# A four-layer graph network: the first layer's two edge passes rewritten as one gather pass with a chunked running-maximum softmax

## The chip, the cores and the metric

The kernel runs on one core of a Trainium2 chip. The metric is device time in microseconds (us), the median of three runs. A second source is one profiled execution, whose instructions, waits and transfers are all recorded.

## What is computed

There are 6250 nodes with 128 features and 100000 edges, sorted by destination node. Four layers follow each other, each with a normalisation in front (`_layernorm`, then a clamp at zero). Layer 0, the one that is rewritten, is attention over the edges that end in the same node, with 4 heads of 32 features:

```
q, k, v = (h @ Wq.T), (h @ Wk.T), (h @ Wv.T)          # each reshaped to (N, 4, 32)
scores = einsum('ehd,ehd->eh', q[src], k[dst]) * 32 ** -0.5
mx  = segment_max(scores, dst);  ex = exp(scores - mx[dst])
den = segment_sum(ex, dst);      a  = ex / den[dst]
ft  = segment_sum(v[src] * a[:, :, None], dst)
x   = x + (ft.reshape(N, 128) @ Wscale.T).reshape(N, 4, 128).sum(axis=1) + h
```

Layers 1 to 3 gather one row of a table for every edge, by the edge's source (and its type), sum the rows by destination, and do small dense work on the nodes. They are not changed.

## The kernel before

**Tiles.** Nodes are held in 49 tiles of 128 and edges in 784 tiles of 128 (`EDGE_TILES`). Because the edges are sorted, an edge tile mostly ends in one node tile, its window. A window's turn to the next lies inside some edge tile, and 48 extra tiles (`EXTRA`) treat those edges a second time, against the next window; 784 + 48 = 832 is `STEPS`. A one-hot matrix built from the edge's destination (compared with 0 to 127) turns sums by destination into a product on TensorE.

**Engines.** Each engine runs its own program, and semaphores order them. GpSimd (POOL) issues the gathers: one indirect DMA for each edge tile, 128 rows, straight code, into a ring of 8 slots (`gather`, L757 to L767). VectorE is DVE, ScalarE is ACT, TensorE is PE, SyncE is SP, which issues plain DMAs. A helper `staged` writes hardware loops in which several stages run at different distances; `link` makes DVE wait for its own last instruction.

**Layer 0 before** goes over the edges twice, with a stage between:

- Preparation, and `d0` (L446 to L451, L877, L1068): q and v of the nodes are written to a table `qv_d` in DRAM, 1 KB a row; k stays in SBUF as `K`.
- The score pass. For each edge tile POOL gathers a row of q and v (L766). DVE builds the one-hot (`build`, L453); PE turns it (L1090); ACT copies it out (L891); PE multiplies it with `K` of the window (L1095); DVE multiplies the result with q (`times`, L469) and sums by head (`total`, L474) into `SW`. SP writes the v half of the ring to DRAM, `v_d` (`save`, L1293), and ACT keeps some q rows (L905) for the 48 extra tiles, which run after the pass, followed by `fold` (L488).
- The softmax, with all scores in SBUF: copies and transposes into rows of 3200 scores (`ST`), four scans over them on DVE for the maximum of each node (L516 to L541), an exponential (L915), transposes back.
- The sum pass. SP loads v back (`load`, L1306), POOL multiplies it with the weights (`weigh`, L801), ACT and DVE build one-hots (L933, L939, L594), PE sums by destination (`a0_step`, L1134), DVE adds PE's result to the sums of the window (`add`, L559), alternately in `SUMS` and `odd_sums`. The two are added (L601), the 48 extra tiles follow (L1143, L569), ACT copies the extra one-hots to `onehot_x` for the later layers (L959), and DVE prepares the denominators (L606 to L608).

The window of a tile is a number in SBUF; DVE and PE read a batch of them into registers (`windows`, L345 and L1033) to address `K` and `SUMS`.

Of the kernel before, what the change touches and what calls it, by code (L numbers as in the profile page):

```python
# [24 lines left out]
P = 128  # L25
N, E, F = 6250, 100000, 128
HEADS, HDIM = 4, 32
RELS = 8
# [17 lines left out]
GROUPS = P // HEADS  # L46
BLOCKS = -(-EDGE_TILES // GROUPS)
ROW = BLOCKS * P
MID = -(-BLOCKS // 4)

BANKS = 4
D0_BANKS = (0, 1, 6, 7)
AHEAD = 4
VB, VSLOTS = 4, 4
VRING = VB * VSLOTS
UNROLL = 2 * VRING
MBATCH = EDGE_TILES // VB
XB = 3
# [83 lines left out]
def graph_layers(nc, x, src, dst, rel, weight1, Wq, Wk, Wv, Wscale, W1, b1, W2, gate2, W3, out):  # L142
    ctx = ExitStack()
    with ctx:
# [9 lines left out]
        def dram(name, shape, dt=F32):  # L154
# [3 lines left out]
        win_d = dram("win_d", (EDGE_TILES + 1,), I32)  # L158
        tile_d = dram("tile_d", (2, EXTRA), I32)
        rows_d = dram("rows_d", (EDGE_TILES, 4 * P))  # L160
        dst_d = dram("dst_d", (GROUPS * ROW + 2,), I32)
        qv_d = dram("qv_d", (NPAD, 2 * F))
        v_d = dram("v_d", (P, EDGE_TILES, F))
# [6 lines left out]
        H = sb("H", [P, NODE_TILES, F])  # L170
        SUMS = sb("SUMS", [P, NODE_TILES, ACCW])
        big = sb("big", [P, 2 * ROW])
        rows = sb("rows", [P, NODE_TILES * ACCW])
        col = sb("col", [P, 2, STEPS])
        row_of = sb("row_of", [P, 2, EDGE_TILES], I32)
        SW = sb("SW", [P, STEPS, HEADS + 1])
        ring = sb("ring", [P, RING, 2 * F])
        onehot = sb("onehot", [P, RING, P])
        onehotT = sb("onehotT", [P, BANKS, P])
        prod = sb("prod", [P, 2, F])  # L180
        hs = sb("hs", [P, TILES, F])
        hT = sb("hT", [P, TILES, F])
        wraw = sb("wraw", [P, 4, F])
        wsraw = sb("wsraw", [P, HEADS, F])
# [3 lines left out]
        w2 = sb("w2", [P, RELS, F])  # L188
        w3 = sb("w3", [P, RELS, F])
# [21 lines left out]
        carry = sb("carry", [P, 4])  # L211
        crow = sb("crow", [1, 4, P + 1])
        gate = sb("gate", [P, TILES, 2, RELS])
        minus1 = sb("minus1", [1, 4], I32)

        K = big[:, 0:NODE_TILES * F].rearrange("p (t f) -> p t f", f=F)
        ST = big[:, 0:ROW]
        FT = big[:, ROW:2 * ROW]
        RI = rows[:, 0:CHUNKS * 3 * P].bitcast(I32).rearrange("p (c k i) -> p c k i", c=CHUNKS, k=3)
        R = big[:, 0:CHUNKS * 4 * P].rearrange("p (c k i) -> p c k i", c=CHUNKS, k=4)  # L220
        spare = rows[:, CHUNKS * 3 * P:CHUNKS * 3 * P + 3 * (EDGE_TILES + 1)].rearrange("p (k e) -> p k e", k=3)
        keep_q = SUMS[:].rearrange("p t f -> p (t f)")[:, 0:NODE_TILES * F].rearrange("p (t f) -> p t f", f=F)
        keep_g = rows[:, 0:NODE_TILES * (F + 1)].rearrange("p (t f) -> p t f", f=F + 1)
        winb_i = spare[:, 0, :].bitcast(I32)
        winb = spare[:, 1, :]
        below = spare[:, 2, :]
        Tst = rows[:, 0:NODE_TILES * (F + 1)].rearrange("p (t f) -> p t f", f=F + 1)
        drow = rows[:, 0:ROW + 2].bitcast(I32)
        MT = rows[:, 0:ROW]
        pen = rows[:, ROW + 2:2 * ROW + 3]  # L230

        onehot_x0 = H[:]
# [7 lines left out]
        vw = big[:, 0:VRING * ACCW].rearrange("p (r f) -> p r f", f=ACCW)  # L240
        odd_sums = rows[:].rearrange("p (t f) -> p t f", f=ACCW)
        onehot_v = big[:, VRING * ACCW:VRING * (ACCW + P)].rearrange("p (r f) -> p r f", f=P)
        vin = ring[:].rearrange("p r (two f) -> p (r two) f", two=2)
        qv_out = rows[:, ROW + 2:ROW + 2 + TILES * 2 * F].rearrange("p (k f) -> p k f", k=TILES)
# [9 lines left out]
        s_scratch = sem("s_scratch")  # L254
# [3 lines left out]
        ROOTS = (1, 4, 5, 6)  # L258
        pe_prep = sem("pe_prep")
        s_dst = sem("s_dst")  # L260
# [7 lines left out]
        s_mid_pe = sem("s_mid_pe")  # L268
        s_mid_cp = sem("s_mid_cp")
        s_fold = sem("s_fold")  # L270
        s_kept = sem("s_kept")
        s_weights = sem("s_weights")
        s_spread = sem("s_spread")
# [6 lines left out]
        q0 = dict(rows=sems("q0_rows", RING), onehot=sem("q0_onehot"), turned=sem("q0_turned"),  # L280
                  copied=sem("q0_copied"), kexp=sem("q0_kexp"), prod=sem("q0_prod"), score=sem("q0_score"),
                  saved=sems("q0_saved", RING))


        a0 = dict(loaded=sems("a0_loaded", VSLOTS), vw=sem("a0_vw"), wcol=sem("a0_wcol"), onehot=sem("a0_onehot"),
                  distance=sem("a0_distance"), onehot_act=sem("a0_onehot_act"), summed=sem("a0_summed"),
                  added=sem("a0_added"))

# [1076 lines left out]
```

## Time and profile before

| | |
|---|---|
| median of three runs (lowest to highest) | 4988.9 us (4984.91 to 4989.86) |
| the profiled execution, its own time | 4992.93 us |
| its span, first to last instruction | 4991.0 us |
| busy: POOL, PE, DVE, ACT | 3340.8, 3295.6, 2547.4, 1598.6 us |
| mean granted clock of TensorE, share of full speed | 0.566 |

The profiled execution takes 2 us more than its span, and 4 us more than the median. Busy shares are averages over stages with different limits, so the profile is read by stage. Layer 0 takes about the first 1700 us.

### The profile page before, as it was taken

How to read it: one execution, taken by the hardware profiler on the slowest of the kernel's cores; microseconds unless marked ns; L12 is line 12 of the kernel's file. 1: busy time of each engine (PE TensorE's matmuls, PEld its weight loads, DVE VectorE, ACT ScalarE, POOL GpSimd, SP SyncE). 2: the span in 40 equal slices, each digit the busy share in tenths (PEclk: the TensorE clock that was granted, in tenths of full speed). 3: DMA queues.
4: the chain of work that ended last, by engine and by line, in shares of the span. 5: the costliest groups of instructions: out<-in, count | busy, mean ns of one | idle time of the engine just before them, and what ended most of it. 6: DMA issues, size and time to landing. Idle time of an engine off the chain costs nothing.

```text
span 4991.0 us, 89268 instructions
## 1 busy us (share of the span) xinstructions
PE 3295.6 (66%) x10374; PEld 2228.6 (45%) x10375; DVE 2547.4 (51%) x9195; ACT 1598.6 (32%) x5477; POOL 3340.8 (67%) x3509
## 2 busy tenths in 40 slices
PE   4777777774776466666666866666666766666666
PEld 3555555553666334443444444344434344443444
DVE  5555555557887544444445644444445544444444
ACT  3333333332665222222224622222222422222221
POOL 2777777772555477777776077777776277777775
PEclk7555555556888555555556955555555855555555
DMA  5555555551444222222221522222221522222222
GB/s 134 149 157 157 157 157 157 157 153 32 138 136 122 51 53 53 53 53 53 53 53 28 208 53 53 52 53 53 53 52 44 211 53 53 53 52 53 53 53 66
DMA packets 307072, 439.07 MB, mean 88 GB/s; under 512 B 71513, under 2 KB 204033, under 8 KB 306866
## 3 DMA queue, kind: packets, MB, share of 16 engines
q0 software_dynamic: 112944, 257.60, 20.6%
q1 hardware_dynamic: 194050, 180.73, 12.1%
q14 instruction: 66, 0.54, 0.0%
q8 instruction: 12, 0.20, 0.0%
HBM read 320.41 MB, written 117.64 MB: 88 GB/s over the span
## 4 chain that ended last, share of the span: by engine, by line
DMA 33%; PE 26%; issue 14%; POOL 13%; DVE 7%; DVEq 3%; ACT 1%; ACTq 1%; SPq 1%; POOLq 0%
DMA ring<-t_d,row_of 23%; PE ps L1186 16%; POOL ring L766 12%; DMA ring<-qv_d,row_of 8%; PE ps L1134 4%; DVE SUMS L559 3%; PE ps L1212 2%; PE ps L1213 2%; DVEq L346 1%; DMA v_d<-ring 1%; PE ps L1143 1%; DVEq L559 1%; ACT SUMS L905 1%; ACTq L897 1%; DVEq L347 0%
## 5 line engine op out<-in xcount | busy, mean ns | idle before, releaser
L766 POOL DMA_INDIRECT ring<-t_d,row_of x2352 | 2224.6, 946 | 868.4 <-issue 390.9
L1186 PE MATMUL ps<-ring,onehot 128*128 128x128 f32 (+1 forms) x4704 | 1854.5, 498 | 1149.4 <-DVE SUMS L559 597.0
L1186 PEld LDWEIGHTS ps<-ring,onehot 128*128 128x128 f32 x4704 | 1178.6, 311 | 1826.3 <-DVE SUMS L559 986.6
L559 DVE TENSOR_TENSOR SUMS<-SUMS,ps 128x128 f32 (+2 forms) x2744 | 793.2, 289 | 1422.6 <-PE ps L1186 1350.8
L905 ACT ACTIVATE rows<-ring 128x128 f32 (+1 forms) x2352 | 730.4, 311 | 2255.2 <-DMA ring<-t_d,row_of 2255.1
L433 DVE TENSOR_SCALAR onehot<-iota_row,col 128x128 f32<-128x128 f32 x3136 | 968.5, 309 | 365.4 <-PE ps L1186 348.2
L766 POOL DMA_INDIRECT ring<-qv_d,row_of x784 | 748.6, 955 | 244.1 <-issue 174.8
L1095 PE MATMUL ps<-big,onehotT 128*128 (+1 forms) x1664 | 609.3, 469 | 19.6 <-DVE prod L469 12.6
L1090 PE MATMUL ps<-ident,onehot 128*128 128x128 f32 x784 | 363.7, 464 | 224.2 <-DVE onehot L433 218.4
L469 DVE TENSOR_TENSOR prod<-ring,ps 128x128 f32<-128x128 f32 x784 | 225.6, 288 | 427.2 <-DMA ring<-qv_d,row_of 414.6
L1095 PEld LDWEIGHTS ps<-big,onehotT 128*128 128x128 f32 x1664 | 411.8, 307 | 69.6 <-issue 32.2
L905 ACT ACTIVATE SUMS<-ring 128x128 f32 x784 | 242.6, 309 | 519.0 <-DMA ring<-qv_d,row_of 518.7
L801 POOL TENSOR_TENSOR big<-ring,SW 128x512 f32<-128x512 f32 (+1 forms) x212 | 236.1, 1127 | 171.0 <-PE ps L1134 151.9
L1134 PE MATMUL ps<-big 128*128 128x133 f32 x1568 | 270.7, 336 | 100.9 <-DVE SUMS L559 93.9
L1090 PEld LDWEIGHTS ps<-ident,onehot 128*128 128x128 f32 x784 | 143.1, 183 | 416.0 <-DVE onehot L433 404.3
L1134 PEld LDWEIGHTS ps<-big 128*128 128x128 f32 x1568 | 246.6, 232 | 125.1 <-DVE SUMS L559 115.4
L891 ACT ACTIVATE onehotT<-ps 128x128 f32<-128x128 f32 x832 | 218.0, 263 | 125.5 <-PE ps L1095 78.1
L474 DVE TENSOR_REDUCE SW<-prod 128x128 f32 (+1 forms) x832 | 232.7, 280 | 0.0
L933 ACT ACTIVATE big<-iota_row,col 128x128 f32<-128x128 f32 x392 | 134.1, 389 | 0.0
L594 DVE TENSOR_TENSOR big<-iota_row,col 128x256 f32<-128x256 f32 x196 | 131.4, 671 | 0.1
L748 POOL TENSOR_TENSOR X<-X,hs 128x128 f32 (+1 forms) x98 | 44.7, 458 | 111.0 <-ACT hs L864 110.4
L559 DVE TENSOR_TENSOR rows<-rows,ps 128x133 f32 x392 | 113.7, 290 | 0.2 <-PE ps L1134 0.2
(176 smaller groups left out, 1690.9 us busy)
## 6 DMA issues: line engine op xcount, KB each, us to landing
v_d<-ring SPq DMA_DIRECT2D x784, 64.0 KB
ring<-v_d SPq DMA_DIRECT2D x196, 256.0 KB, 2.8
t_d<-rows SPq DMA_DIRECT2D x98, 512.0 KB, 2.6
ring<-t_d,row_of POOLq DMA_INDIRECT x2352, 2.5
ring<-qv_d,row_of POOLq DMA_INDIRECT x784, 2.9
qv_d<-rows SPq DMA_DIRECT2D x49, 128.0 KB, 1.7
ring<-v_d SPq DMA_DIRECT2D x48, 64.0 KB, 1.9
t_d<-rows SPq DMA_DIRECT2D x3, 838.5 KB, 15.0
```

Of the source, the lines that this page charges most:

```text
L433: return v.tensor_scalar(where, iota_row[:], col[:, 0, bass.ds(step, 1)], col[:, 1, bass.ds(step, 1)] if weighted else None, ALU.is_equal, ...
L469: v.tensor_tensor(prod[:, k % 2, :], rows_of(k, r, *at), ps[4 + k % BANKS][:, 0:F], ALU.mult).then_inc(q0["prod"], 1)
L474: v.tensor_reduce(SW[:, bass.ds(s + base, 1), 0:HEADS], prod[:, k % 2, :].rearrange("p (a h d) -> p a h d", a=1, h=HEADS), AX.X, ALU.add). ...
L559: v.tensor_tensor(to[:, at, 0:width], to[:, at, 0:width], ps[k % RING][:, 0:width].rearrange("p (a f) -> p a f", a=1), ALU.add).then_inc(g ...
L766: g.indirect_dma_start(ring[:, k, 0:width], None, table, bass.IndirectOffsetOnAxis(ap=row_of[:, kind, s:s + 1], axis=0)).then_inc(q["rows" ...
L801: g.tensor_tensor(vw[:, j * VB:j * VB + n, 0:F].rearrange("p s (h d) -> p s h d", h=HEADS), vin[:, j * VB:j * VB + n, :].rearrange("p s (h ...
L891: a.activation(onehotT[:, k % BANKS, :], ps[k % BANKS][:, 0:P], ACT.Copy).then_inc(q0["copied"], 1)
L905: a.activation(where[:, bass.ds(at, 1), 0:width], ring[:, k, 0:width].rearrange("p (a f) -> p a f", a=1), ACT.Copy).then_inc(done, 1)
L1090: t.transpose(ps[k % BANKS][:, 0:P], hot, ident[:]).then_inc(q0["turned"], 1)
L1095: t.matmul(ps[4 + k % BANKS][:, 0:F], onehotT[:, k % BANKS, :], K[:, bass.ds(w[0] if w else s + 1, 1), :].rearrange("p a f -> p (a f)"), s ...
L1134: t.matmul(ps[k % RING][:, 0:ACCW], onehot_v[:, k, :], vw[:, k, :], start=True, stop=True).then_inc(a0["summed"], 1)
L1186: t.matmul(ps[k][:, 0:width], onehot[:, k, :], ring[:, k, 0:width], start=True, stop=True).then_inc(g["summed"], 1)
```

## The change

Only layer 0 and its preparation are rewritten. The new unit is a quad of four edge tiles. All 832 steps (extra tiles included, at their place in the order) make 208 quads; 8 quads make a chunk, 26 in all. One loop, written out in straight code on every engine, does the following for quad i in step s = i, and for the older quad b = s - 10 at the same time:

- POOL gathers the rows of q and v of four tiles into `held`, 14 quads deep, which replaces the ring; v stays there, so nothing is saved to DRAM and loaded back. A gather waits until `times` of quad i - 4 and `weigh` of quad i - 14 are done.
- SP loads the destinations of the quad's edges, relative to the window, repeated to all 128 partitions (`relB`, 256 KB). DVE compares them with the partition's number (`make_hotT`, 128 x 512), which gives the turned one-hot without a product or a copy.
- PE multiplies it with `K` (`expand`, four products); DVE does `times` and `total` for the whole quad.
- After every eighth quad the chunk's scores are turned, and the running maximum of each node is found within the chunk by scans (`row_max`, `turns`, `below_max`), with the value carried from the chunk before. If a chunk raises a maximum of a node that had begun earlier, the sums so far of the one window are lowered by a factor (`lower`).
- For quad b: DVE weighs v (`weigh`, moved from POOL), ACT builds four upright one-hots (`make_hot`) and the weight columns (`columns`), PE sums (`value`), DVE adds into `SUMS` (`add0`, four).

The windows are no longer sent through DRAM: the preparation computes them with counts on DVE and two products on PE, then gathers the edge rows into the order of the 832 steps (seven indirect DMAs). The loads of x and the weights move from SP's queue to ACT's; those of the last layers' weights to after the loop. The copy of the extra one-hots (L959) is replaced by building them on DVE ahead of layer 1's pass.

```diff
@@ VectorE: the new loop (helpers below it)
+            v.wait_ge(s_zeroed, 1)
+            make_hotT(0)
+            for s in range(QUADS + LAG + 1):
+                i, b, a, c, step = s, s - LAG, s - LAG - 1, s // SCAN - 1, s % SCAN
+                adds = [lambda k=k: add0(a * QUAD + k) for k in range(QUAD)] if 0 <= a < QUADS else [lambda: None] * QUAD
+                if 0 <= a < QUADS and a % 4 == 0:
+                    near_windows(a)
+                if i < QUADS:
+                    times(i)
+                adds[0]()
+                if i + 1 < QUADS:
+                    make_hotT(i + 1)
+                adds[1]()
+                if step == 0 and 0 <= c < SCANS:
+                    row_max(c)
+                if step == 1 and 0 <= c < SCANS:
+                    below_max(c)
+                if i < QUADS:
+                    total(i)
+                adds[2]()
+                if 0 <= b < QUADS:
+                    weigh(b)
+                adds[3]()
+                if step == SCAN - 2 and i < QUADS:
+                    segments(s // SCAN)
+                if step == 0 and 0 <= c < SCANS:
+                    turns(c)
+                if 0 < b < QUADS and b % SCAN == 0:
+                    if b % 4 == 0 and b * QUAD not in at_win:
+                        near_windows(b)
+                    lower(b // SCAN)
...
+            def make_hotT(i):
+                v.wait_ge(q0["spread"][i % 2], 16 * (i // 2 + 1))
+                at_least(v, q0["kexp"], i - 1)
+                v.tensor_scalar(hotT[:, i % 2, :], relB[:, i % 2, :], iota_col[:, 0:1], None, ALU.is_equal).then_inc(q0["hot"], 1)
+            def row_max(c):
+                v.wait_ge(sm["turned"], c + 1)
+                at_least(v, sm["turned_w"], c)
+                link(v.tensor_tensor_scan(run[:], pen[:, 0:P], ps[6][:, 0:P], LOWEST, ALU.add, ALU.max))
+                link(v.tensor_tensor_scan(top[:, ::-1], pen[:, 1:P + 1][:, ::-1], run[:, ::-1], LOWEST, ALU.add, ALU.max), f"row{c}")
+            def turns(c):
...
+                v.wait_ge(sm["entered"], 2 * (c + 1))
...
+                link(v.tensor_tensor_scan(turn_f[:], turn_p[:, 0:n], vals, LOWEST, ALU.add, ALU.max))
+                link(v.tensor_tensor_scan(best[:, ::-1], turn_p[:, 1:n + 1][:, ::-1], turn_f[:, ::-1], LOWEST, ALU.add, ALU.max))
+                link(v.tensor_tensor(drop[:], turn_v[:, :, 0], turn_m[:, :, 0], ALU.subtract))
+                link(v.tensor_copy(turn_v[:, :, 0], turn_m[:, :, TURNS - 1]), f"turns{c}")
+            def weigh(i):
+                c, j = i // SCAN, i % SCAN
+                v.wait_ge(sm["weights"], c + 1)
+                at_least(v, a0["summed"], QUAD * (i - 1))
+                v.tensor_tensor(vw[:, i % 2, :, 0:F].rearrange("p j (h d) -> p j h d", h=HEADS),
+                                held[:, tiles4(i), F:2 * F].rearrange("p j (h d) -> p j h d", h=HEADS),
+                                weight[:, c % 2, j * QUAD:(j + 1) * QUAD, :].unsqueeze(3).to_broadcast([P, QUAD, HEADS, HDIM]),
+                                ALU.mult).then_inc(a0["weighed"], 1)
+            def near_windows(i):
+                n = min(4, QUADS - i) * QUAD
...
+                v.reg_load(regs, win0[0:1, i * QUAD:i * QUAD + n])
@@ GpSimd
-            gather(q0, qv_d[:, :], 2 * F, 0, [q0["prod"], s_kept], q0["saved"])
+            for i in range(QUADS):
+                at_least(g, q0["prod"], i - NEAR + 1)
+                at_least(g, a0["weighed"], i - HOLD + 1)
+                for k in range(QUAD):
+                    t = i * QUAD + k
+                    g.indirect_dma_start(held[:, t % (HOLD * QUAD), :], None, qv_d[:, :],
+                                         bass.IndirectOffsetOnAxis(ap=src_of[:, t:t + 1], axis=0)).then_inc(q0["rows"][i % NEAR], 16)
...
-            weigh(MBATCH, VB)
@@ ScalarE
+            def make_hot(i):
+                k = i % 2
+                at_least(a, a0["summed"], QUAD * (i - 1))
+                for j in range(QUAD):
+                    a.activation(hot0[:, k, j, :], iota_row[:], ACT.Abs, scale=-1.0,
+                                 bias=rel_of[:, i * QUAD + j:i * QUAD + j + 1]).then_inc(a0["distance"], 1)
+                a.wait_ge(a0["distance"], QUAD * (i + 1))
+                a.activation(hot0[:, k], hot0[:, k], ACT.Relu, scale=-1.0, bias=ones[:, 0:1]).then_inc(a0["onehot"], 1)
@@ TensorE
+            for s in range(QUADS + LAG):
+                i, b, c, step = s, s - LAG, s // SCAN - 1, s % SCAN
+                if step == 1 and 0 <= c < SCANS:
+                    turn_back(c)
+                if i + 1 < QUADS:
+                    expand(i + 1)
+                if step == 0 and 0 <= c < SCANS:
+                    turn_row(c)
+                if step == SCAN - 1 and i < QUADS:
+                    turn_scores(s // SCAN)
+                if step == 1 and 0 <= c < SCANS:
+                    turn_weights(c)
+                if 0 < b < QUADS and b % SCAN == 0:
+                    spread_drop(b // SCAN)
+                if 0 <= b < QUADS:
+                    value(b)
@@ SyncE
-            staged(sp, EDGE_TILES, RING, [(0, save)])
...
-            staged(sp, MBATCH, VSLOTS, [(0, load)])
+            for i in range(QUADS):
...
+                at_least(sp, q0["hot"], i - 1)
+                sp.dma_start(relB[:, i % 2, :], bass.AP(rel_d.tensor, i * QUAD * P, [[0, P], [1, QUAD * P]])).then_inc(q0["spread"][i % 2], 16)
```

The functions that the loops call and that are not shown: `segments` (four small instructions on DVE, linked), `below_max` (one copy and three 128 x 128 instructions, linked), `lower` (two small instructions, linked); on ACT `enter` (two copies of 256 elements from one partition), `split` (one such copy), `weights_of` (exponential, and a copy after PE's transpose); on PE `turn_row` (four transposes of one column), `turn_back` (two products of one column).

## Rows read from the trace of the kernel before

**Rows 1.** Busy time by stretch: length, then PE, PEld, DVE, ACT, POOL, PEclk, DMA.
```profile
127.40:1115.00 987.60, 766.02 (x2355) 532.19 (x2356) 547.74 (x2347) 379.65 (x1565) 748.56 (x784) 0.50 0.56 156
1228.00:1633.00 405.00, 290.72 (x1664) 264.39 (x1664) 319.87 (x998) 237.33 (x848) 236.12 (x212) 0.83 0.47 132
```
**Rows 2.** The gathers by source line (min/median/max ns), then one in the timeline.
```profile
L766 POOL DMA_INDIRECT ring<-qv_d,row_of x784: 942/949/5195, 127.4 to 1113.9; - x196
...
132.87 0.94 POOL L766 DMA_INDIRECT ring<-qv_d,row_of  x1 [0.30 <-issue]
```
**Rows 3.** Waits in the score pass: total us, times, longest.
```profile
DVE prod L469 <- DMA ring<-qv_d,row_of: 410.8, 748, 1.4
```
**Rows 4.** Timeline, where layer 0's edge work ends.
```profile
1635.93 0.24 DVE L608 SCALAR_TENSOR_TENSOR dtmp<-SUMS 128x49 f32<-128x49 f32 x1
```
**Rows 5.** Groups by line and shape on DVE: busy us, mean ns.
```profile
L684 DVE TENSOR_TENSOR rows<-ps,gate 128x512 f32<-128x512 f32 x49 | 33.9, 691 | 6.2 <-PE ps L1213 3.9 <-issue 0.8
L373 DVE TENSOR_SCALAR rows<-rows,next_col 48x784 f32<-48x784 f32 x1 | 0.6, 620 | 0.0
L375 DVE TENSOR_REDUCE fewf<-rows 48x1 f32<-48x784 f32 x1 | 1.0, 961 | 0.0
L381 DVE TENSOR_TENSOR rows<-rows 1x784 f32<-1x784 f32 x1 | 1.0, 965 | 0.0
L559 DVE TENSOR_TENSOR rows<-rows,ps 128x133 f32 x392 | 113.7, 290 | 0.2 <-PE ps L1134 0.2
L523 DVE TENSOR_TENSOR_SCAN crow<-crow 1x128 f32<-1x128 f32 x1 | 0.4, 411 | 0.0
L516 DVE TENSOR_TENSOR_SCAN big<-rows,big 128x3200 f32<-128x3200 f32 x1 | 6.8, 6824 | 0.0
```
**Rows 6.** The chain, where DVE's sequencer loads 16 registers, until its next instruction.
```profile
1138.96 1.11 DVEq L350
...
1141.01 0.06 DVEq L469
```
**Rows 7.** Timeline, four 128-column products (x8 instructions) at either clock.
```profile
1640.82 2.08 PE L1167 MATMUL ps<-wsT,ring 128*128 128x128 f32 x8 [1.22 <-ACT ring L970]
...
1647.63 1.06 PE L1167 MATMUL ps<-wsT,ring 128*128 128x128 f32 x8
```
**Rows 8.** Groups by line and shape on ACT.
```profile
L933 ACT ACTIVATE big<-iota_row,col 128x128 f32<-128x128 f32 x392 | 134.1, 389 | 0.0
L939 ACT ACTIVATE big<-big,SW 128x256 f32<-128x256 f32 x196 | 96.4, 493 | 0.0
L872 ACT ACTIVATE row_of<-ps 128x256 int32<-128x256 f32 x6 | 1.8, 400 | 0.0
```
**Rows 9.** DMA issues: count, KB, median us to landing.
```profile
ring<-v_d SPq DMA_DIRECT2D x196, 256.0 KB, 2.8
...
ring<-qv_d,row_of POOLq DMA_INDIRECT x784, 2.9
```
**Rows 10.** Timeline, a load repeated to 128 partitions, and DVE waiting for it and the next.
```profile
44.23 0.35 SPq L1268 DMA_DIRECT2D rows<-win_d  x1
...
49.36 0.57 DVE L372 CAST rows<-rows 128x785 f32<-128x785 int32 x1 [13.98 <-DMA win<-win_d]
```
**Rows 11.** Timeline, POOL's first gather and DVE's instructions at that time.
```profile
127.37 5.20 POOL L766 DMA_INDIRECT ring<-qv_d,row_of  x1 [5.16 <-DMA qv_d<-rows]
...
127.09 3.49 DVE L499 TENSOR_TENSOR rows<-rows 128x3201 f32<-128x3201 int32 x1 [2.60 <-DMA qv_d<-rows]
130.62 1.83 DVE L500 TENSOR_SCALAR rows<-rows 128x3201 f32<-128x3201 f32 x1
132.48 1.07 DVE L433 TENSOR_SCALAR onehot<-iota_row,col 128x128 f32<-128x128 f32 x5
```
**Rows 12.** Timeline of the preparation: statistics of x, and the first work of `d0`.
```profile
25.46 9.92 DVE L368 BATCH_NORM_STATS2 stats<-X 128x6 f32<-128x128 f32 x49 [9.76 <-DMA X<-in_x]
...
70.97 1.65 ACT L864 ACTIVATE hs<-X,shift,rstd 128x128 f32<-128x128 f32 x4 [0.85 <-DVE shift L419]
```

More of the change, by code:

```diff
@@ new lines, in times, with total @@
+            def times(i):
+                v.wait_ge(q0["kexp"], i + 1)
+                v.wait_ge(q0["rows"][i % NEAR], 16 * QUAD * (i // NEAR + 1))
+                at_least(v, q0["score"], i - 1)
+                v.tensor_tensor(prod[:, i % 2, :].rearrange("p (j f) -> p j f", j=QUAD), held[:, tiles4(i), 0:F],
+                                ps[i % 2][:].rearrange("p (j f) -> p j f", j=QUAD), ALU.mult).then_inc(q0["prod"], 1)
+            def total(i):
+                c, j = i // SCAN, i % SCAN
+                v.wait_ge(q0["prod"], i + 1)
+                if j == 0:
+                    at_least(v, sm["turned"], c - 1)
+                v.tensor_reduce(score[:, c % 2, :, j * QUAD:(j + 1) * QUAD].rearrange("p h j -> p j h"),
+                                prod[:, i % 2, :].rearrange("p (j h d) -> p j h d", j=QUAD, h=HEADS),
+                                AX.X, ALU.add).then_inc(q0["score"], 1)
@@ L554, in body, with add @@
+            def add(width, g):
                 def body(s, k, r, w):
@@ new lines, in columns, with enter @@
+            def columns(i):
+                c, j = i // SCAN, i % SCAN
+                at_least(a, a0["summed"], QUAD * (i - 1))
+                a.activation(vw[:, i % 2, :, F:F + HEADS], weight[:, c % 2, j * QUAD:(j + 1) * QUAD, :],
+                             ACT.Copy).then_inc(a0["wcol"], 1)
+            def enter(c):
+                a.wait_ge(sm["row"], c + 1)
+                if c:
+                    a.wait_ge(dve_step, mark[f"turns{c - 1}"])
+                for where, kind in ((turn_v[:, :, 1:TURNS], 0), (turn_p[:, 0:HEADS * TURNS].rearrange(
+                        "a (h e) -> a h e", h=HEADS)[:, :, 1:TURNS], 1)):
+                    a.activation(where.rearrange("a h (g j) -> a h g j", j=2),
+                                 ps[7][0:1, kind * 2 * P:(kind + 1) * 2 * P].rearrange("a (j h g) -> a h g j", j=2, h=HEADS),
+                                 ACT.Copy).then_inc(sm["entered"], 1)
@@ new lines, in turn_back, with turn_weights, spread_drop @@
+            def turn_back(c):
+                t.wait_ge(sm["split"], c + 1)
+                for j in range(2):
+                    ins = t.matmul(ps[6][:, P + j:P + j + 1], turn_f[0:1, j * P:(j + 1) * P], ones[0:1, 0:1], start=True, stop=True)
+                ins.then_inc(sm["back"], 1)
+            def turn_weights(c):
+                t.wait_ge(sm["exp"], c + 1)
+                t.transpose(ps[7][:, 0:P], run[:], ident[:]).then_inc(sm["turned_w"], 1)
+            def spread_drop(c):
+                i = c * SCAN
+                t.wait_ge(a0["onehot"], i + 1)
+                t.matmul(ps[6][:, 132:132 + HEADS], hot0[0:1, i % 2, 0, :], drop[:], start=True, stop=True).then_inc(sm["drop"], 1)
@@ L1274, in _ @@
[L1274 to L1281 removed]
+            sp.wait_ge(dve_step, mark["pairs"])
+            nfull = (CHUNKS - 1) * P
```

728 lines of the change are left out of this document (346 added, 382 removed).

## The prediction

> **What bounds the kernel now.** I read busy time by stretch first [rows 1]. Layer 0 has two long stretches. The score pass, 987.6 us, has POOL busy for 748.6 us; the sum pass, 405 us, has PE, DVE, ACT and POOL at 58 to 79% each, none of them full. The softmax and the extra tiles lie in the 113 us between.
>
> The gathers [rows 2] say what 748.6 us of POOL means. One indirect DMA takes 0.949 us and the next starts 0.30 us after it, with no other engine named. From the second gather (132.87) to the last (1113.9) are 782 steps in 981.0 us: 1.2545 us each. POOL is full at 76% busy. The other side of this is DVE's wait [rows 3]: 748 of 784 times `times` waited for the rows, 410.8 us in all. So the score pass costs its gathers, and whatever fits beside them is free. The sum pass, with no gathers in it, is paid in full: that is what the change can win.
>
> The stretch to compare runs from the first gather, 127.4, to the end of the denominators, 1635.93 + 0.24 = 1636.2 [rows 4]: 1508.8 us.
>
> **What the new loop needs per chunk** (8 quads, 32 gathers).
>
> POOL: 32 × 1.2545 = 40.1 us, if the gathers keep their pace. They are 832 now: the 48 extra tiles are gathered too, 48 × 1.2545 = 60 us that the old pass did not have.
>
> DVE, per quad, by shapes of the old trace [rows 5]: `times` 0.69 (128 x 512, one operand in PSUM); `make_hotT` 0.62 × 512/784 = 0.40, taken as 0.45 for its fixed part; `total` 0.96 × 512/784 = 0.63, taken as 0.68; `weigh` likewise 0.68; four adds 4 × 0.29 = 1.16. The sum is 3.66. Consecutive starts lie closer than this: in the group of five one-hots of 0.28 us that took 1.07 us together [rows 11], the step is 0.20, so some 0.06 to 0.08 of each instruction is hidden. Eight instructions give 3.66 - 0.46 = 3.2 us, 25.6 per chunk.
>
> Once per chunk DVE adds: `row_max`, two scans of 0.41; `turns`, two scans of 260 elements, 0.41 + 132 × 0.0021 = 0.69 each (slope from the 3200-element scan), and two instructions of some 0.16; `segments`, `below_max` and `lower`, ten of 0.16 to 0.29, 2.6 us; 16 links at about 0.04. Sum 5.8 us. The register loads: 16 registers took from 1138.96 to 1141.01, 2.05 us [rows 6]. `near_windows` comes twice per chunk and once more for `lower`: 6.15 us. DVE in all: 25.6 + 5.8 + 6.15 = 37.6 us of 40.1; without the overlap 41.3. DVE is as full as POOL, and which of them is first is the question of this prediction.
>
> PE: each quad has two groups of four products. A group takes 2.08 us at the granted half clock (1.2 GHz) and 1.06 at the full one [rows 7]. At half clock 16 groups are 33.3 us, with seven small jobs (about 0.4 each) and four loads of 8 registers 37 to 40; at full clock about 22. The clock was 0.50 in the score pass with PE 78% busy and 0.83 in the sum pass with 72% [rows 1], so I can't tell which the loop gets. Either fits, the first barely.
>
> ACT: four distances at 0.39, one clamp of 512 at most 2 × 0.49, the columns at most 0.3: 2.6 to 2.8 us per quad [rows 8], 23 per chunk with `enter`, `split` and exponentials. It has room.
>
> SP: `relB` of quad i is issued when `make_hotT(i - 2)` is done, some 9 us before it is needed. A 256 KB load landed in 2.8 us [rows 9]; a load repeated to 128 partitions, as this one is, was issued at 44.23 and used at 49.36, 5.1 us [rows 10]. Hidden by 4 us at least. The writes of v to DRAM go, so the transfer engines have no more to do than before.
>
> **The chunk's end.** The chain there is long: scores turned, `row_max`, four transposes, `enter`, `turns`, `split`, `turn_back`, `below_max`. DVE waits in it once or twice, about 1 us each, for PE and ACT; behind it wait `times` and the adds, and for these PE. With the loads it puts DVE some 2 to 3 us late after the first steps of a chunk. The gathers are not hurt by that: a gather waits for `times` three quads and for `weigh` of the same step back, 15 us minus the landing (2.9) [rows 9] and DVE's step (3.2), so 8 us of lateness are free, and DVE recovers in the six plainer steps.
>
> **POOL beside DVE.** One row is against the change. The first gather took 5.20 us instead of 0.95 and ended at 132.57, while DVE ran 3.49 us with two operands in SBUF and 1.83 us from SBUF to SBUF and ended at 132.45 [rows 11]. The next gather, from 132.87, overlapped the five one-hots of 0.28 us and took 0.94 [rows 2, 11]. So long DVE instructions held POOL and short ones did not; `make_hotT` (0.45) and `weigh` (0.68), two SBUF operands, lie between. Lower bound: nothing, as with one-hots. Upper bound: both hold a gather for their length, 1.13 us per quad, 235 us in all. If each only hits a single instant of a gather at random, (0.45² + 0.68²)/(2 × 1.2545) = 0.27 per quad. They are nearer in length to the one-hots, so I take 0.15, 208 × 0.15 = 31 us, and keep both ends.
>
> The Trainium skill ("SBUF — State Buffer", Who interferes with whom) says that DVE and GpSimd share one pair of SBUF ports as an exclusive lock: a DVE instruction in a two-port mode, or one with two SBUF inputs against a GpSimd instruction that reads SBUF, blocks the other fully for its length. By that, with every quad's two instructions in the way, the loop would be 235 us longer (an estimate by that page), against 31 by my reading of the rows; the first gather agrees with it, the gather beside the one-hots does not show it.
>
> **The end of the loop.** After the last landing (2.9) nothing is gathered, and the lag is paid: the last quad's step 3.2; the last chunk's chain, with its two scans, `turns` and `below_max` (0.8 + 1.7 + 1.1), seven PE and ACT hops of 0.4 to 1.0 and waits, about 9; eight quads of sums, one per ACT's 2.6, 21; the last products and adds 3. Together 36, bounds 28 to 46. The denominators cost 2.1 as before.
>
> New stretch: 832 × 1.2545 = 1043.7, + 31 + 2.9 + 36 + 2.1 = 1115.7. Against 1508.8: **-393**.
>
> **The rest.** Preparation: the trip of the windows through DRAM goes (DVE idle 13.98 us for it [rows 10]), but DVE gets about 40 linked instructions, counts and tables, of 0.2 to 1 us, and the statistics of x (9.92 us from 25.46 [rows 12]), which filled that idle time, come after them. `d0` started at 70.97. I add up some 38 us of DVE work behind the edges, plus waits for seven gathers and two groups of products: start at 61 to 75. `d0` loses 48 one-hots on DVE but PE and ACT are as long. I take -8, bounds -20 and +6. At the end ACT's copy of the one-hots (L959) goes; most of it ran beside other work, so I take -1.5, bounds 0 and -5. Building the one-hots on DVE instead (48 × 0.28 = 13 us) falls where layer 1's table is written and first gathered. Layers 1 to 3: nothing; their loops and gathers are the same.
>
> Sum: 4991.0 - 393 - 8 - 1.5 = 4588.5 span; the profiled execution's own time 4992.93 - 402.5 = 4590; by the median, 4988.9 - 402.5, **4586 us**.
>
> **Rivals.**
>
> 1. DVE's chain is the pace. It stands at 37.6 of 40.1; three stalls of 1 us at the chunk's end that aren't recovered, or POOL holding DVE up in `weigh` by 0.3, make 43 to 46. Then 26 × (43 - 40.1) = 75 to 26 × 5.9 = 153 in place of the 31: 4630 to 4708. For it: the loads and links are all in DVE's order. Against: 8 us of slack, and overlap counted only where rows show it. 22%.
> 2. POOL is held more than I take, each quad by 0.27 up to 1.13: 4586 - 31 + 55 = 4610, up to 4790. For it the first gather, against it the one-hots. The lower part lies in my forecast; beyond 4625: 10%.
> 3. PE stays at 1.2 GHz and its order with DVE costs 41 to 43 a chunk: 26 × 0.9 to 2.9, 4578 to 4630. It ends inside the same range; 5% as the sole pace beyond 4620.
> 4. Slower than before: `relB` becomes the pace. With two buffers a load has two steps. The gain of 402 and the 31 are lost if a chunk takes 40.1 + 433/26 = 56.8 us, 7.1 a step, so if a load takes over 13 us (two steps less `make_hotT` and its wait). The nearest rows are 2.8 and 5.1; a step between could only be reached by much worse contention with the gathers, whose transfers kept the engines 0.56 busy [rows 1]. At 14 us the time would be about 5000. 3%.
>
> No change (within 0.2%, about 10 us, what a measurement here can tell) would need the same by accident: 1%. My forecast, gathers as the pace with little stretch, 4545 to 4625: 57%. Better than 4545 (no stretch and a preparation 20 us shorter): 2%. Leaving out that 2%, the 4% that end near or above the old time, and the top of rivals 1 and 2, the range is **4545 to 4695**. Faster 0.96, same 0.01, slower 0.03.
>
> **What would show it.** Right: the gathers' pitch in the new loop is 1.25 to 1.30 and POOL names no long wait; layer 0's stretch is about 1115 us; DVE waits for rows in the plain steps and not in the first ones of a chunk; 36 us lie between last landing and denominators. Rival 1: POOL waits for `times` or `weigh` once a chunk, and DVE has no wait for rows. Rival 2: gathers of 1.1 to 1.6 us, no wait between. Rival 3: PE idle under 5% at clock 0.50. Rival 4: `make_hotT` waits for a DMA. Wrong altogether if `d0` starts after 80 us, or if layers 1 to 3 take other than their 3355 us.

## The result, and the profile of the changed kernel

The changed kernel takes 4592.24 us, median of 4 runs (4590.96 to 4594.18), against 4989.38 of the kernel before on the same chip: a ratio of 0.9206, 95% interval 0.919 to 0.9222. The forecast was 4586, the range put on record 4545 to 4695 (4545 to 4625 with the gathers as the pace). The profiled run has a span of 4591.3 us and an own time of 4593.09.

Read the stretches first, as in [rows 1]. The columns are the window, its length, busy time of PE, PEld, DVE, ACT and POOL, the granted clock, the DMA share and GB/s. The windows are the loop from first to last gather, the end of the loop, and what follows up to layer 1's scaled rows:

```profile
121.70:1190.60 1068.90, 702.88 (x3532) 628.58 (x3533) 763.64 (x2003) 461.92 (x1338) 815.68 (x832) 0.72 0.56 155
1190.60:1240.90 50.30, 27.59 (x108) 22.97 (x106) 25.88 (x77) 24.16 (x67) 0.30 (x1) 0.54 0.10 26
1240.90:1270.00 29.10, 19.26 (x147) 18.40 (x147) 21.89 (x76) 8.73 (x18) 12.91 (x14) 0.79 0.00 1
```

POOL is 76% busy in the loop, as in the old score pass. Again that is full, as the gathers' own view says (minimum, median and maximum in ns, start of the first and the last, and what ended the idle time before them, in us and times):

```profile
L860 POOL DMA_INDIRECT arena<-qv_d,src_of x832: 942/947/1349, 121.7 to 1189.7; - x167
its engine sat idle before it (us, times) until:
  issue: 221.5, 727
  DVE vw L570: 28.0, 92
  DMA qv_d<-arena: 4.4, 1
  DVE ring L516: 3.7, 12
```

The 28.0 us put down to `weigh` are 92 gaps of 0.30, the gap that stands before every gather with or without a name [rows 2]; the list of waits gives 0.3 as the longest. So no gather waited for a buffer. The median of 947 ns is the old one (949), and no gather takes the 5195 of the old first one any more. But the mean is not the median:

```profile
L860 POOL DMA_INDIRECT arena<-qv_d,src_of x832 | 816.0, 981 | 257.7 <-issue 221.5 <-DVE vw L570 28.0 <-DMA qv_d<-arena 4.4
```

The mean is 981: 151 of the 832 gathers are longer than 970. From 121.69 to 1189.75 are 831 steps: 1.2853 us each, against 1.2545 before.

The timelines of POOL and of DVE show what stands beside one of the long gathers:

```profile
504.26 0.95 POOL L860 DMA_INDIRECT arena<-qv_d,src_of  x1 [0.30 <-issue]
505.51 0.95 POOL L860 DMA_INDIRECT arena<-qv_d,src_of  x1 [0.30 <-issue]
506.76 1.31 POOL L860 DMA_INDIRECT arena<-qv_d,src_of  x1 [0.30 <-issue]
```
```profile
505.77 0.69 DVE L524 TENSOR_REDUCE score<-ring 128x16 f32<-128x512 f32 x1
506.37 0.29 DVE L589 TENSOR_TENSOR SUMS<-SUMS,ps 128x133 f32 x1
506.57 0.69 DVE L570 TENSOR_TENSOR vw<-arena,weight 128x512 f32<-128x512 f32 x1
```

`weigh` (L570, both operands in SBUF) ran from 506.57 to 507.26. The gather began under it, at 506.76, and ended at 508.07, 0.81 after it. In the gather of 505.51 `total` (L524) began, as long but with one operand, and the gather took 0.95. These lines alone don't set the two apart, as the one gather began under its DVE instruction and the other ahead of it. A count over the same trace, from 200 to 1190 us, does: of the gathers that began 0.1 to 0.5 us behind the start of a `weigh`, all 70 took longer than 0.97, and of those that began as far behind the start of a `total`, none of 80.

The end of the loop, the last gather on POOL and then DVE:

```profile
1189.75 1.16 POOL L860 DMA_INDIRECT arena<-qv_d,src_of  x1 [0.30 <-issue]
```
```profile
1196.80 0.69 DVE L516 TENSOR_TENSOR ring<-arena,ps 128x512 f32<-128x512 f32 x1 [5.20 <-DMA arena<-qv_d,src_of]
...
1240.89 0.36 DVE L675 SCALAR_TENSOR_TENSOR rden<-SUMS 128x196 f32<-128x196 f32 x1
1241.29 1.38 DVE L676 RECIPROCAL rden<-rden 128x196 f32<-128x196 f32 x1
1242.70 0.25 DVE L677 SCALAR_TENSOR_TENSOR dtmp<-SUMS 128x49 f32<-128x49 f32 x1
```

The last quad's rows are there at 1196.8, 5.9 us after the last gather left POOL (7.1 after it began); the sums are complete 44.1 us later. The stretch from the first gather to the end of the denominators is 1242.95 - 121.69 = 1121.3 us, for 1508.8.

The same POOL instruction, the clearing of the sums for layer 1, dates what follows, first before and then after:

```profile
1666.53 5.53 POOL L781 MEMSET SUMS<- 128x6517 f32 x1 [10.15 <-DVE dinv L632]
```
```profile
1270.00 5.54 POOL L867 MEMSET SUMS<- 128x6517 f32 x1 [9.69 <-DVE dinv L701]
```

It gives the sum of the change in the spans: first gather 5.7 us earlier (127.4 to 121.7), the stretch -387.5, from the denominators to this instruction 30.3 to 27.0, -3.3, and from there to the end 3324.5 to 3321.3, -3.2. Together -399.7, from 4991.0 to 4591.3.

### The profile page after: what moved, and what is told of

Its sections match the earlier page's. It is cut to its first block, busy times and chain, and to the rows that moved or that the text cites. A ratio compares the mean times of both kernels' runs of the same rounds, so it can differ in the third digit from the quotient of the medians.

```text
span 4591.3 us, 69252 instructions
## 1 busy us (share of the span) xinstructions
PE 2932.5 (64%) x9820; PEld 2053.5 (45%) x9820; DVE 2404.7 (52%) x7764; ACT 1444.4 (31%) x4416; POOL 3168.7 (69%) x3355
## 4 chain that ended last, share of the span: by engine, by line
PE 30%; DMA 29%; issue 15%; POOL 12%; DVE 10%; DVEq 3%; ACT 1%; SPq 0%; ACTq 0%; POOLq 0%
DMA ring<-t_d,row_of 25%; PE ps L1290 18%; POOL ring L845 7%; POOL arena L860 4%; DVE SUMS L641 3%; PE ps L1188 3%; DMA arena<-qv_d,src_of 3%; PE ps L1229 2%; PE ps L1317 2%; PE ps L1318 2%; DVE SUMS L589 2%; DVEq L581 1%; PE ps L1255 1%; DVEq L641 1%; DVE vw L570 0%
## 5 line engine op out<-in xcount | busy, mean ns | idle before, releaser
L1034 ACT ACTIVATE arena<-ring 128x128 f32 (+1 forms) x2352 | 730.3, 310 | 2251.3 <-DMA ring<-t_d,row_of 2249.7
L641 DVE TENSOR_TENSOR SUMS<-SUMS,ps 128x128 f32 (+1 forms) x2352 | 679.5, 289 | 1339.5 <-PE ps L1290 1336.9
L860 POOL DMA_INDIRECT arena<-qv_d,src_of x832 | 816.0, 981 | 257.7 <-issue 221.5
L474 DVE TENSOR_SCALAR onehot<-iota_row,col 128x128 f32<-128x128 f32 x2352 | 748.3, 319 | 350.5 <-PE ps L1290 342.0
L1188 PE MATMUL ps<-big,ring 128*128 x1664 | 353.1, 379 | 269.3 <-DVE ring L510 268.3
L1188 PEld LDWEIGHTS ps<-big,ring 128*128 128x128 f32 x1664 | 306.2, 276 | 302.9 <-issue 302.1
L1229 PE MATMUL ps<-vw,onehot 128*128 128x133 f32 x1664 | 348.7, 374 | 69.4 <-DVE SUMS L589 65.1
L962 ACT ACTIVATE onehot<-iota_row,rel_of 128x128 f32<-128x128 f32 x832 | 264.5, 389 | 375.3 <-PE ps L1229 375.3
L1229 PEld LDWEIGHTS ps<-vw,onehot 128*128 128x128 f32 x1664 | 312.1, 275 | 98.8 <-issue 74.3
L589 DVE TENSOR_TENSOR SUMS<-SUMS,ps 128x133 f32 x832 | 236.6, 284 | 26.1 <-PE ps L1229 19.9
L524 DVE TENSOR_REDUCE score<-ring 128x16 f32<-128x512 f32 x208 | 141.6, 681 | 1.8
L570 DVE TENSOR_TENSOR vw<-arena,weight 128x512 f32<-128x512 f32 x208 | 142.0, 683 | 0.2 <-issue 0.2
```

Of the source, the lines that this page charges most:

```text
L474: return v.tensor_scalar(where, iota_row[:], col[:, 0, bass.ds(step, 1)], col[:, 1, bass.ds(step, 1)] if weighted else None, ALU.is_equal, ...
L589: v.tensor_tensor(to, to, ps[2 + t % QUAD][:, 0:ACCW].rearrange("p (a f) -> p a f", a=1), ALU.add).then_inc(a0["added"], 1)
L641: v.tensor_tensor(to[:, at, 0:width], to[:, at, 0:width], ps[k % RING][:, 0:width].rearrange("p (a f) -> p a f", a=1), ALU.add).then_inc(g ...
L860: g.indirect_dma_start(held[:, t % (HOLD * QUAD), :], None, qv_d[:, :], bass.IndirectOffsetOnAxis(ap=src_of[:, t:t + 1], axis=0)).then_inc ...
L962: a.activation(hot0[:, k, j, :], iota_row[:], ACT.Abs, scale=-1.0, bias=rel_of[:, i * QUAD + j:i * QUAD + j + 1]).then_inc(a0["distance"], 1)
L1034: a.activation(where[:, bass.ds(at, 1), 0:width], ring[:, k, 0:width].rearrange("p (a f) -> p a f", a=1), ACT.Copy).then_inc(done, 1)
```

## The experiments

The theory that was tested: the gathers set the loop's pace, DVE's chain has some room beside them, and the 0.03 us by which a gather grew comes from DVE instructions with two SBUF operands. The rivals: DVE's chain is the pace too (rival 1), PE is (rival 3), and, for the growth, any long DVE instruction or the transfers. Kernels of one group shared a chip. On the first group's chip the changed kernel had a ratio of 0.9216 (0.9203 to 0.9229), with 4991.33 for the kernel before, so 0.001 is 5 us.

> The changed kernel itself, beside the others on the same chip: 4588 to 4596 by every theory.

It took 4600.9 us, 5 above that bound. The kernel before was 2 us slower on this chip, which explains a part; the two ratios, 0.9206 and 0.9216, lie within each other's intervals. Differences are taken from ratios for this reason. The two profiles of this one kernel differ as well: the gathers were busy for 816.0 us in the first and for 822.0 here, and a `weigh` was under way at the start of 70 and of 79 of the long ones. So 6 us of gather time between two profiles need no cause in an edit.

**Half of the gathers.**

```diff
...
-                for k in range(QUAD):
+                for k in range(QUAD if i < HOLD else QUAD // 2):
```

> From the fifteenth quad on only the first two of a quad's four tiles are gathered; the other two rows of the buffer keep what an earlier quad left there, so the output is not the reference's. POOL then needs 20.6 us a chunk instead of 41.1. Theory (the gathers set the loop's pace and DVE is next, at the 37.6 us a chunk of the prediction): the loop falls to what DVE needs, 37 to 39 us a chunk, so 24 chunks x 2 to 4 us = 50 to 100 us less than the changed kernel's 4592, some 4490 to 4540, and DVE's wait for rows all but goes. Rival 1 (DVE's chain already sets the pace together with the gathers): within 20 us of 4592. Rival 3 (PE at 1.2 GHz in order with DVE): the clock near 0.50 and PE idle under 5%, also within 20 us.

Measured: 4503.72 us, ratio 0.9023 (0.9009 to 0.9037), 0.0193 or 96 us less. (Its output is not the layer's: half of the rows are not gathered.) The gathers now wait:

```profile
L862 POOL DMA_INDIRECT arena<-qv_d,src_of x444: 943/947/1390, 122.4 to 1093.2; - x148
its engine sat idle before it (us, times) until:
  DVE vw L572: 452.8, 189
```

This is what rival 1 would have looked like: POOL idle, `weigh` named for it, up to 4.9 us at a time. DVE has no idle time but for its own loads of registers (the 1.7 us before `times`) and short waits for PE and ACT. From the timeline, one of its chunks:

```profile
600.16 0.69 DVE L518 TENSOR_TENSOR ring<-arena,ps 128x512 f32<-128x512 f32 x1 [1.73 <-issue]
...
603.17 0.68 DVE L518 TENSOR_TENSOR ring<-arena,ps 128x512 f32<-128x512 f32 x1
604.23 0.29 DVE L591 TENSOR_TENSOR SUMS<-SUMS,ps 128x133 f32 x1 [0.38 <-PE ps L1231]
...
616.41 0.69 DVE L518 TENSOR_TENSOR ring<-arena,ps 128x512 f32<-128x512 f32 x1 [1.74 <-issue]
...
635.57 0.29 DVE L600 TENSOR_TENSOR SUMS<-SUMS,factor 128x128 f32 x1 [1.28 <-ACT factor L1008]
...
637.90 0.69 DVE L518 TENSOR_TENSOR ring<-arena,ps 128x512 f32<-128x512 f32 x1 [1.73 <-issue]
```

Two `times` eight quads apart, 600.16 and 637.90, are 37.7 us apart; over the steady chunks, `weigh` to `weigh`, it is 37.0 to 37.9. The prediction's sum was 37.6. In the changed kernel a chunk is 32 x 1.2853 = 41.1. So DVE's chain, with every wait that it has for PE and ACT in it, fits with 3.6 us to spare. That settles rival 1: 24 chunks x (32 x 1.292 of the changed kernel on this chip - 37.5) = 24 x 3.9 = 93 us, nearly the whole of what the run gained. The clock was 0.78 here between 250 and 1050 us and 0.73 in the changed kernel, so the waits for PE may be a little longer there. Rival 3 falls by the changed kernel's own trace: its sign was a clock near 0.50 with PE idle under 5%, and the loop ran at 0.72 with PE busy for 702.88 of 1068.90 us.

**A load more, a load less.**

```diff
+                if 0 <= a < QUADS and a % SCAN == 0:
+                    near_windows(a)
```

> One more load of 16 registers on DVE once per chunk, 2.05 us each, 26 of them, 53 us of DVE's time. Theory (gathers are the pace, DVE has some 3 us a chunk to spare): 0 to 8 us above the changed kernel's 4592, and the gathers' mean duration and the gaps between them stay at 0.98 and 0.30 us. Rival 1 (DVE is the pace): 40 to 53 us above, about 4640, and POOL waits for times or weigh once a chunk.

Ratio 0.9215 (0.9201 to 0.9229). But the added load is not in the program that ran. DVE's loads of registers in the changed kernel, in fourth_load and in two_loads (the next run):

```profile
L581 DVEq TENSOR_LOAD <-win x77: 1095/1099/1349, 181.8 to 1227.9; - x77
```
```profile
L581 DVEq TENSOR_LOAD <-win x77: 1096/1100/1357, 180.3 to 1226.9; - x77
```
```profile
L581 DVEq TENSOR_LOAD <-win x52: 1095/1100/1353, 181.1 to 1227.5; - x52
```

The first two are the same 77, where 26 more were meant, and both programs have 69252 instructions. fourth_load is thus the changed kernel a third time (gathers 981 ns in the mean) and says nothing on DVE's time.

```diff
-                if 0 <= a < QUADS and a % 4 == 0:
+                if 0 <= a < QUADS and a % 4 == 0 and a * QUAD not in at_win:
```

> The third of the chunk's loads of 16 registers on DVE is left out (it repeats the one just made for lower), so DVE has 1.7 us a chunk less to do; in the run with half of the gathers DVE's own chain took 37.5 us a chunk against 41.1 for the gathers. Theory (gathers are the pace): no change against the changed kernel beyond 4 us, ratio to the kernel before 0.921 to 0.922. Rival 1 (DVE is the pace): 26 x 1.7 = 45 us less.

4587.08 us, ratio 0.9206 (0.9194 to 0.9219): no change that can be told from the 0.9206 and 0.9216 of the changed kernel. (Second group; the kernel before took 4982.84 on its chip.) Here 25 loads are gone, 25 x 1.73 = 43 us of DVE's time, and rival 1 would have had them back. That falls to the theory; more time on DVE is tried by one_input below.

**What holds a gather.** Two kernels add the same length of DVE work on top of two_loads, once with two operands in SBUF and once with one. The operation and the width of what is written (512 columns or 16) differ too; weights_psum, below, keeps both as they are.

```diff
+                if i < QUADS - 2 and i % 4:
+                    idle, again = shared[:, 2 * QUAD * P:3 * QUAD * P], prod[:, i % 2, :]
+                    v.tensor_tensor(idle, again, again, ALU.mult)
```
```diff
...
+                    v.tensor_reduce(idle[:, 0:16], again.rearrange("p (a e) -> p a e", a=16), AX.X, ALU.add)
```

> On top of two_loads, three quads in four get one more DVE instruction, a 128x512 product of an SBUF tile with itself into an unused place: two operands in SBUF, 0.68 us, 154 of them, 3.6 us of DVE a chunk (37.5 - 1.7 + 3.6 = 39.4, still below 41.1). Theory (a gather waits out a DVE instruction with two SBUF operands when its one instant falls into it): at random such an instruction costs 0.68 x 0.68 / (2 x 1.285) = 0.18 us, half of that as weigh does: 154 x 0.09 to 0.18 = 14 to 28 us more than two_loads, and a gathers' mean of 0.995 to 1.015. Rival (length alone, or transfers): like the next kernel. Rival 1 (DVE as the pace): 45 to 80 us more, like the next one too.

> The same as two_inputs, with the added instruction a sum over the same 512 columns: one operand in SBUF, the same 0.68 us. Theory: DVE's time alone costs nothing and one operand holds no gather, so within 4 us of two_loads and a gathers' mean of 0.98. Rival (any long DVE instruction holds a gather): like two_inputs, 14 to 28 us more. Rival 1 (DVE as the pace): 45 to 80 us more.

two_inputs: 4613.89 us, ratio 0.9259 (0.9246 to 0.9271), 27 us above two_loads. one_input: 4595.08, ratio 0.9221 (0.9208 to 0.9233), 8 above, where at most 4 was expected; its interval overlaps that of two_loads. The groups of the gathers, two_inputs and then one_input:

```profile
L863 POOL DMA_INDIRECT arena<-qv_d,src_of x832 | 844.2, 1015 | 257.6 <-issue 224.8 <-DVE vw L570 21.9 <-DVE ring L516 6.4
```
```profile
L863 POOL DMA_INDIRECT arena<-qv_d,src_of x832 | 822.1, 988 | 257.6 <-issue 224.5 <-DVE vw L570 22.5 <-DVE ring L516 6.1
```

In two_loads the group was busy for 817.5 us, with the same idle time. So the 27 us of two_inputs are 844.2 - 817.5 = 26.7 us of longer gathers, and nothing else. About half of it, 13.6 us, stands behind the added instruction itself (35 gathers); another 8.0 came because `weigh` was under way at the start of 103 long gathers, for 77 in two_loads. What an added instruction does directly is shown by the pairs in the timelines:

```profile
502.07 0.68 DVE L626 TENSOR_TENSOR shared<-ring 128x512 f32<-128x512 f32 x1
```
```profile
502.10 1.47 POOL L863 DMA_INDIRECT arena<-qv_d,src_of  x1 [0.30 <-DVE vw L570]
```
```profile
513.04 0.68 DVE L626 TENSOR_REDUCE shared<-ring 128x16 f32<-128x512 f32 x1
```
```profile
513.14 0.95 POOL L863 DMA_INDIRECT arena<-qv_d,src_of  x1 [0.30 <-DVE vw L570]
```

The first two lines are of two_inputs, the last two of one_input. Both gathers begin just after the DVE instruction did; only the one with two operands holds its gather, which ends at 503.57, 0.82 after DVE. Counted over all pairs between 200 and 1190 us: of added instructions that began 0.02 to 0.5 us before a gather, 35 of 36 held it in two_inputs, 0 of 38 in one_input; of those that began together with it or up to 0.2 us behind, none did in either. In one_input the group grew by 4.6 us all the same: `weigh` fell on a gather's start more often (91 long gathers for 77 in two_loads, of some 770). That the added work moved its phase is likely but not shown, as two profiles of the unchanged kernel differ by 6.0. The other 3 of its 8 us are not explained. The run does show that DVE has room: 154 x 0.68 = 105 us of added work cost 8 us at most, where rival 1 had 45 to 80.

**weigh without its second SBUF operand.**

```diff
+                a.wait_ge(sm["copied"], c + 1)
+                at_least(a, a0["weighed"], SCAN * c)
+                a.activation(ps[5][:, 0:P], weight[:, c % 2].rearrange("p g h -> p (g h)"), ACT.Copy).then_inc(sm["weights"], 1)
...
-                                weight[:, c % 2, j * QUAD:(j + 1) * QUAD, :].unsqueeze(3).to_broadcast([P, QUAD, HEADS, HDIM]),
+                                ps[5][:, j * QUAD * HEADS:(j + 1) * QUAD * HEADS].rearrange("p (g h) -> p g h", h=HEADS)
+                                .unsqueeze(3).to_broadcast([P, QUAD, HEADS, HDIM]),
...
-                    at_least(t, a0["added"], i * QUAD + j - QUAD + 1)
-                    t.matmul(ps[2 + j][:, 0:ACCW], hot0[:, i % 2, j, :], vw[:, i % 2, j, :], start=True, stop=True).then_inc(a0["summed"], 1)
+                    at_least(t, a0["added"], i * QUAD + j - 2)
+                    t.matmul(ps[2 + (i * QUAD + j) % 3][:, 0:ACCW], hot0[:, i % 2, j, :], vw[:, i % 2, j, :], start=True, stop=True).then_inc(a0["summed"], 1)
```

> The weights that weigh multiplies with are copied by ACT once per chunk into a PSUM bank of their own (the four products of the sums then take turns in three banks), so weigh has one operand in SBUF instead of two; nothing else of DVE's work changes. Theory (a gather is held only when DVE is inside an instruction with two SBUF operands at one instant, some 0.13 us after the gather's start; 71 of the 771 gathers looked at were held so by weigh, 18.3 us of their 27.6 us above 0.947): the gathers' mean falls from 0.981 to 0.955 to 0.962, the time by 16 to 24 us, to 4568 to 4576. Rival (any long instruction of DVE holds a gather, or the longer ones come from the queue of transfers): mean 0.98 as before and no change beyond 4 us. Rival 1 (DVE is the pace): no change, or a little slower by the three banks.

Ratio 0.9179 (0.9167 to 0.9192): 0.0037, some 18 us less than the changed kernel beside it.

```profile
L861 POOL DMA_INDIRECT arena<-qv_d,src_of x832 | 797.0, 958 | 257.6 <-issue 225.7 <-DVE vw L570 20.4 <-DVE ring L516 7.0
```

The mean falls to 958, by 19.0 us in all against the changed kernel's first profile (816.0) and by 25.0 against after_again's on this chip (822.0). A profile is a single execution, and this one took 4570.23 us where the median was 4581.77, so the 18 us of the ratios are the safer figure. `weigh` is as long as before and still crosses the gathers' starts, but in none of the 82 cases in which it began 0.1 to 0.5 us ahead of one was that gather longer; in the changed kernel all 70 of these held theirs. What is left, 10 us, stands beside `make_hotT`, whose ends the long gathers follow in the same way, and the scans.

**The end of the loop.** The last run joins weights_psum and two_loads and moves `weigh` ahead of the adds once nothing is gathered:

```diff
+                early = i >= QUADS and 0 <= b < QUADS and b % SCAN != 0
+                if early:
+                    weigh(b)
                 adds[0]()
...
-                if 0 <= b < QUADS:
+                if 0 <= b < QUADS and not early:
                     weigh(b)
```

> weights_psum and two_loads together, and in the steps after the last gather weigh stands ahead of the four adds instead of behind the third: in the tail a quad's products waited for weigh, which waited for the third add, and PE idled 1.0 us in each 3.1. Theory: the gathers' mean of weights_psum (0.955 to 0.96, 19 us less than the changed kernel) and a tail 4 to 7 us shorter, together 22 to 27 us less than the changed kernel, ratio 0.916 to 0.917. Rival (the tail is ACT's one-hots at 2.2 to 2.6 us a quad, so the order of DVE doesn't matter): only what weights_psum brought, 0.918.

4569.39 us, ratio 0.917 (0.9157 to 0.9182): the fastest version, a fraction of a per cent ahead of the changed kernel. The tail, from `times` of the last quad to the denominators, is 1180.94 to 1220.20, 39.3 us for 44.1, as expected. two_loads alone had 42.8 and weights_psum alone 44.6, so some 3.5 of the 4.8 us are the new place of `weigh`. As a time, the step from 0.9179 to 0.917 lies inside the intervals. PE's lines in the tail, the changed kernel and then this one, show the gap that went:

```profile
1222.21 2.11 PE L1229 MATMUL ps<-vw,onehot 128*128 128x133 f32 x8 [0.98 <-DVE SUMS L589]
1225.29 2.11 PE L1229 MATMUL ps<-vw,onehot 128*128 128x133 f32 x8 [0.97 <-DVE SUMS L589]
```
```profile
1200.98 7.43 PE L1236 MATMUL ps<-vw,onehot 128*128 128x133 f32 x26 [1.07 <-DVE SUMS L590]
...
1211.71 6.84 PE L1236 MATMUL ps<-vw,onehot 128*128 128x133 f32 x24 [1.79 <-DVE SUMS L590]
```

Before, each quad's eight instructions (2.11) are followed by a wait of 1 us for the adds; now 26 and 24 of them follow each other without such a wait.

## Why the prediction was right

**The pace.** Right, and shown: POOL waits for nobody in the loop, DVE's chain by itself takes 37.5 us a chunk (37.6 by the sum), 25 register loads less did not move the time, and 105 us more of DVE's work moved it by 8 at most. That the sum came so near is in part luck. In the chunk shown above the instructions of the quads took 25.0 us (25.6 in the sum) and those of the chunk's end 6.0 with their links (5.8). Two of the three register loads show as 1.74 and 1.73 us of idle time (2.05 taken), and the third ran beside work and the 1.28 us in which DVE waited for ACT's `factor`. Loads and waits for PE and ACT together were 6.8 us, where the sum had 6.15 for the loads and nothing for the waits.

**POOL beside DVE.** The term was 31 us, 0.15 a quad. The pitch says 832 x (1.2853 - 1.2545) = 25.6 us, 0.12 a quad, and 31.6 by after_again's pitch of 1.2925; of the 27.6 us above 0.947 each in the first profile's 771 gathers of the steady part, 18.3 followed `weigh`. The value was right, the reason given for it only half, so its closeness is in part luck. It was not that shorter instructions hold less than long ones: a gather is held by an instruction with two SBUF operands that is under way when the gather starts, for the rest of that instruction, and not at all by one that starts behind it. `total`, as long as `weigh`, holds none. `make_hotT`, which compares one operand with a column, holds gathers too: 5.6 of the 27.6 us (see the last section). The "single instant" of the prediction's middle estimate (0.27) was the right picture, with too long a reach. A held gather ends 0.82 us after `weigh`, and one that is not held takes 0.947 from its start, so the last 0.13 us of `weigh` cost nothing. With 0.55 us in place of 0.68 its formula gives 0.55² / (2 x 1.285) = 0.118 us for each `weigh`, 23 us for the 193 of the steady part (an estimate from these rows), for the 18.3 found; a favourable phase isn't needed for it. The phase does count where work is added: the long gathers behind `weigh` were 70 and 79 in the two profiles of the changed kernel, 91 in one_input and 103 in two_inputs.

The Trainium skill ("SBUF — State Buffer", Who interferes with whom) names the same instructions: two SBUF inputs contend with a GpSimd instruction that reads SBUF, a sum over one does not; the runs agree, 35 of 36 held against 0 of 38. By its lock, with each such instruction in a gather's way for its whole length, the price was 235 us (the estimate in the prediction, by that page), and the measurement is 25.6: a gather has to begin under the instruction to be held. Nor did a gather that began first hold `weigh`: the 154 of the steady part that began under one took 0.68 to 0.69 us.

**The chunk's end.** The gathers lost nothing to it, as predicted. That DVE's waits for rows fall into the plain steps could be read only in part: the list of waits names the rows for 40.4 us in 19 cases, and much of the rest of the idle time before `times` is put down to "issue", which mixes the register loads with such waits.

**The end of the loop.** The mis-sized term. After the last gather 2.9 + 36 us were taken, 5.9 + 44.1 came. The 36 counted a quad of the tail at ACT's 2.6 us; it was 3.1, because DVE's order puts `weigh` behind the third add and so PE's next products behind their own sums. best shows it: with `weigh` ahead, some 3.5 us of the 8 are gone.

For the last rows the trace names a likely cause that no run has tried. The change put two loads of the later layers' weights (512 KB each) behind the loop, and SP issued them just ahead of the last gather; the transfer engines were then 0.90 busy, for 0.56 in the loop:

```profile
1188.51 0.38 SPq L1395 DMA_DIRECT2D shared<-in_L_gnn_weight  x1
1188.94 0.58 SPq L1396 DMA_DIRECT2D shared<-in_L_gnn_W  x1
```
```profile
1190.00:1194.00 4.00, 1.15 (x8) 0.98 (x8) 1.49 (x6) 2.11 (x6) 0.90 (x1) 1.00 0.90 237
```

In half_gathers these loads left 6 us after the last gather began, and `times` used its rows 4.8 us after that start without a wait, against 7.1 in the changed kernel. The 2.9 was small in any case: it is a median from a gather's start [rows 9], and the old kernel used its last rows 4.7 us after its last gather began (1113.91 to 1118.57).

The -393 for the stretch became -387.5: 5 us less for the loop, 11 more for its end.

**The small terms.** The preparation brought 5.7 of the 8 us; what follows the denominators brought 3.3 where the prediction had 1.5 for the copy on ACT; layers 1 to 3, taken as unchanged, were 3.2 shorter, which can't be told from nothing: the same stretch took 3321.3, 3323.7 and 3317.9 us in the profiles of the changed kernel, after_again and fourth_load. These are read from the traces, with no run of their own. **Rival 4** found nothing: `make_hotT` waited for a load once, 6.1 us, at the start.

## What to carry to other kernels

When a loop moves beside another, sum the chain of every engine per period before and after, waits included, and ask how much is free: here 3.6 us of 41, which is why 387 of the 521 us that stood behind the score pass could vanish under the gathers. An engine that is always waiting for nobody is the pace at any busy share (76% here), and its time can then be changed only by its count, its pitch and what holds each one. Beside indirect gathers, give DVE instructions an operand in PSUM where one is there anyway, and look again at a hand-written order in the steps where its partner is missing: the best place for an instruction in the loop was not the best in the tail. And before a run without a change is taken as evidence, see in its trace that the edit is there: fourth_load's was not.

## What the runs showed of the hardware

- A gather (0.947 us) that starts 0.1 to 0.5 us into a `weigh` (two SBUF operands) ends 0.81 to 0.82 us after the end of `weigh`, in all 70 cases of the changed kernel's first profile; no `weigh` that began during a gather held it. `make_hotT`, a 512-column comparison against a column, held all 24 gathers that began 0.1 to 0.3 us into it in the same way, and 21 more that it met later, 0.38 to 0.44 us after their start; these ended 0.12 to 0.13 after it. The old first gather ended 0.12 after L500 [rows 11].
- The other way round, a gather holds `make_hotT`: the 26 that began 0.46 to 0.69 us after a gather's start took 0.51 to 0.73 us instead of 0.48, and ended 0.24 to 0.25 after the gather's end.

```profile
508.38 0.95 POOL L860 DMA_INDIRECT arena<-qv_d,src_of  x1 [0.30 <-issue]
```
```profile
508.90 0.67 DVE L510 TENSOR_SCALAR ring<-shared,iota_col 128x512 f32<-128x512 f32 x1 [0.17 <-issue]
```

- PE's granted clock was 0.73 in the loop's steady part with PE busy for 538 of 800 us, against 0.50 in the old score pass, where the engine was busy for 766.0 of 987.6 [rows 1]: more idle time of PE came with more time at 2.4 GHz, and which of the two brought the other is not shown.
